# Pool waits for its last landings and resets its DMA state before the block ends, in a mixture-of-experts and linear-attention kernel

### What does this kernel compute?

```python
x = L0_attn_x                                    # (8, 1024, 128) fp32
xn = _layernorm(x, axis=-1)
# attention: q, k = elu(.)+1, k gated by a sigmoid, causal mask, divided by sum(q * cumsum(k))
# feed-forward:
scores = (einsum('btd,ed->bte', x, router_w) + router_b) / temp      # E = 8 experts
gates = _sinkhorn(scores)                                            # 3 iterations
topk_vals, topk_idx = jax.lax.top_k(gates, 2)
topk_gates = topk_vals / (sum(topk_vals) + 1e-8)
g = relu(einsum('btd,edf->btef', x, wg)); p = einsum('btd,edf->btef', x, wp)   # FF = 256
all_out = einsum('btef,efd->bted', g * p, wo)
expert_out = sum(take_along_axis(all_out, topk_idx) * topk_gates)
x = x + attention(xn) + feed_forward(xn)
```

### What does the change do?

```diff
@@ -615,6 +615,9 @@
                         ap=row(n)[:, k, TOKEN:TOKEN + 1].bitcast(U32), axis=0),
                         row(n)[:, k, BASE], None, bounds_check=last_token, oob_is_err=False)\
                         .then_inc(row_out[q], 16)
+            for n in range(2 * NE - NB, 2 * NE):
+                pool.wait_ge(row_out[n % NB], gone_after(n))
+            pool.dma_reset()
 
         @block.scalar
         def _(act):
```

### Where does the old version spend its time?

The page is one execution under the profiler, slowest core; times in us unless marked ns, Lnnn a source line. Parts: engine busy times, 40 slices in busy tenths (PEclk is TensorE's granted clock), DMA queues, the critical chain, the costliest instruction groups (busy, mean ns, idle before and its releaser), DMA issues.

```text
span 365.3 us, 8755 instructions
## 1 busy us (share of the span) xinstructions
PE 331.2 (91%) x2560; PEld 301.9 (83%) x2560; DVE 268.4 (73%) x726; ACT 236.1 (65%) x437; POOL 268.1 (73%) x364
## 2 busy tenths in 40 slices
PE   0788989879999999998999999999999999999980
PEld 0678748647888888876999999999899999999970
DVE  3898889998988888887576676567666667667640
ACT  2669854323767667566777775788677777777530
POOL 3496999975777776557577777777777777777773
PEclk9999999987999999999999999999999999999995
DMA  6999999999344342348599987617665565572110
GB/s 172 255 295 336 333 334 307 290 297 275 121 145 146 105 145 89 117 115 249 164 318 377 346 246 203 173 54 194 187 196 158 151 172 164 150 225 74 50 39 5
DMA packets 64189, 70.97 MB, mean 194 GB/s; under 512 B 6002, under 2 KB 59006, under 8 KB 64144
## 3 DMA queue, kind: packets, MB, share of 16 engines
q1 hardware_dynamic: 54016, 48.70, 49.0%
q0 software_dynamic: 8672, 21.19, 16.0%
q10 hardware_dynamic: 1456, 0.53, 0.7%
HBM read 28.54 MB, written 43.04 MB: 196 GB/s over the span
## 4 chain that ended last, share of the span: by engine, by line
PE 75%; DVE 12%; DMA 3%; issue 3%; POOL 2%; SPq 2%; ACT 2%; POOLq 0%; ACTq 0%; DVEq 0%
PE psum L1765 17%; PE psum L1750 8%; PE psum L1752 8%; PE psum L1751 8%; PE psum L1572 4%; PE psum L1654 4%; PE psum L1636 4%; DMA rows<-in_L_attn_x 3%; PE psum L1463 3%; PE psum L1516 2%; POOL out L614 2%; PE psum L1740 2%; PE psum L1554 2%; PE psum L1557 2%; PE psum L1519 2%
## 5 line engine op out<-in xcount | busy, mean ns | idle before, releaser
L592 POOL DMA_INDIRECT by_lower<-rows,slot_u x64 | 64.4, 1006 | 28.7 <-issue 18.4
L614 POOL DMA_INDIRECT out<-rows x70 | 68.9, 985 | 21.4 <-issue 16.5
L1750 PE MATMUL psum<-xT_high,w_now 128*128 128x256 f32 x256 | 77.1, 301 | 1.9 <-DVE xT_low L1387 1.1
L1765 PE MATMUL psum<-w_expert,hT 128*128 x560 | 75.4, 276 | 1.0 <-DVE hT L1396 0.7
L825 ACT ACTIVATE w_now<-w_split 128x1024 fp32r x63 | 66.7, 1059 | 14.7 <-PE psum L1752 14.7
L1751 PE MATMUL psum<-xT_low,w_now 128*128 128x256 f32 x256 | 71.6, 280 | 0.0
L1752 PE MATMUL psum<-xT_high,w_now 128*128 128x256 f32 x256 | 71.5, 279 | 0.0
L603 POOL DMA_INDIRECT by_upper<-rows x58 | 57.2, 987 | 17.7 <-issue 11.6
L1400 DVE TENSOR_TENSOR hT<-relu,psum 128x512 f32<-128x512 f32 x64 | 44.0, 688 | 35.5 <-ACT relu L844 18.0
L1765 PEld LDWEIGHTS psum<-w_expert,hT 128*128 128x128 f32 x560 | 68.7, 191 | 1.4 <-issue 1.3
L844 ACT ACTIVATE relu<-psum 128x512 f32<-128x512 f32 x64 | 38.2, 598 | 22.0 <-PE psum L1752 21.9
(11 more groups left out here) (277 smaller groups left out, 660.3 us busy)
## 6 DMA issues: line engine op xcount, KB each, us to landing
by_lower<-blank SPq DMA_DIRECT2D x1, 10140.0 KB, 34.4
by_upper<-blank SPq DMA_DIRECT2D x1, 10062.0 KB
rows<-by_upper SPq DMA_DIRECT2D x32, 258.0 KB, 3.0
rows<-by_lower SPq DMA_DIRECT2D x26, 260.0 KB, 4.3
rows<-in_L_attn_x SPq DMA_DIRECT2D x8, 512.0 KB, 9.8
lead_row<-by_lower SPq DMA_DIRECT2D x6, 260.0 KB
out<-rows POOLq DMA_INDIRECT x70, 2.5
w_expert<-in_L_ffn_wg SPq DMA_DIRECT2D x8, 128.0 KB, 2.5
```

The source lines that it names most:

```text
L592: pool.indirect_dma_start(by_lower, bass.IndirectOffsetOnAxis(ap=slot_u[:, t:t + 1], axis=0), rows[:, t, :], None)\
L614: pool.indirect_dma_start(out_rows, bass.IndirectOffsetOnAxis(ap=row(n)[:, k, TOKEN:TOKEN + 1].bitcast(U32), axis=0), row(n)[:, k, BASE], ...
L1750: pe.matmul(target, high, x_high, start=True, stop=False)
L1765: last = pe.matmul(psum[:, 4 + n % 2, k * D:(k + 1) * D], hT[:, n % 3, f, k * P:(k + 1) * P], weights, start=(f == 0), stop=(f == FB - 1))
```

### How fast was the old version?

| | before |
|---|---|
| median of 3 runs | 367.17 us |
| runs | 365.33 to 368.34 us |
| profiled execution: its own time | 365.33 us |
| profiled execution: span | 365.3 us |
| PE busy | 331.2 us (91%) |
| POOL busy | 268.1 us (73%) |
| scatters to `out` issued by Pool (L614) | 70, 985 ns each, 2.5 us from issue to landing |
| PEclk in 40 slices | 9 in nearly all, 5 in the last |

### What was predicted before the run?

It took TensorE to bound most of the span and Pool's drain at the block's closing to set the end: 3.9 - 0.7 (reset) - 0.4 (remaining drain) = 2.8 us off 367.2 us, giving 364.4 us, range 362.7 to 367.8 us.

### What happened to the run time?

Faster: a run takes 1.2% less time than it did.

| | before | changed |
|---|---|---|
| median | 366.25 us (4 runs) | 361.67 us (4 runs) |
| runs | 365.16 to 368.34 us | 361.17 to 362.36 us |
| ratio | | 0.9882, 95% interval 0.9849 to 0.9915 |
| profiled span | 365.3 us | 360.5 us |

The changed kernel is faster by 4.6 us in the medians and by 4.3 us by the ratio, whose interval allows 3.1 to 5.5 us. A gain of over 1%, which is what was measured, had been given a chance of 0.27.

A forecast was written before the change was run, and what follows sets the result against it.

The forecast's parts named there:

- What bounds the end: At the block's closing: Pool's DRAIN, 9.435 us, sets the end, with about 3.9 us of it after the last landing.
- The mechanism: At the block's end: resetting Pool's DMA record shrinks the drain's bookkeeping of scatters to about 0.39 us.
- Issued but not yet retired: In Pool's drain at the block's end: the scatters whose bookkeeping was supposed to make up its long tail.
- What bounds the stretch ahead of it: Before the tail: TensorE bounds the kernel over most of its span; only Pool and the DMA queues remain behind it.
- The price of reset and drain: Behind the last landing: reset 0.7 us by estimate, remaining drain 0.4 us, set against the 3.9 us.
- the prediction's own sum: At the kernel's tail: 3.9 - 0.7 - 0.4 = 2.8 us off.
- The bound that no gain above 3.9 us was possible: From the last landing to the drain's end: the most the change could save, 3.9 us (1.06%).
- The time it started from: Whole kernel before the change: 367.2 us, from which the 2.8 us were taken.
- The opposite case: After 361.1 us: fixed-table drain, roughly 5.1 us whole behind the reset; 1.9 us slower, 369.1 us; slower by over 1%: 0.08.

### Why was the prediction right in its mechanism and too small in its gain?

The main cause of the gain: at the end of the block Pool's drain worked for 5.14 us through a record of scatters that had already been issued, 0.081 us for each entry (62 to 63 entries by that price, of 204 scatters), and since it starts at the end of Pool's last issue, 1.2 us before the last landing, about 4 us of it stood alone on the path to the end. The reset clears the record in 0.29 us, and the drain behind it takes 0.045 us. From the last landing to the end of the span it was 4.2 us before and is 0.7 us now: 3.5 us of the 4.6 us between the medians.

**What bounds the end: right.** The prediction put the end on Pool's drain, between the last landing and the common barrier. (It also said that all engines but Pool had drained by 355.6 us; SyncE, which waits for the landings, drained at 361.3 us, and nothing hangs on that.) With that drain left out of the block and nothing else changed the kernel took 361.98 us, the same as with the reset alone (361.98 us).

**The mechanism: right, but not by the waits.** It expected the reset to shorten the drain's bookkeeping. With the reset alone the kernel had the whole gain (ratios 0.989 and 0.988 in two comparisons). With the waits alone it was no faster but somewhat slower (367.26 us against 365.5 us, ratio 1.0033 with an interval from 1.0000 to 1.0065), because the 5.14 us then began only behind the last landing. "Issued but not yet retired" has to be read as a record that Pool keeps, not as data on its way: behind 64 scatters that had all landed a drain took 5.27 us.

**What bounds the stretch ahead of it: incomplete.** The prediction called the kernel bound by TensorE over most of its span. From 179 to 355 us TensorE was busy for 99% of the time, but from 179.5 us on Pool issued its 140 scatters one per 1.29 us without a gap over 0.34 us, and ended last. A drain of 5.30 us put in front of them moved the end by 4.8 us.

**The price of reset and drain: too high; this is the step of the sum that failed.** The prediction took 3.9 us for the part of the drain behind the last landing, which was right, and set against it 0.7 us for the reset and 0.4 us for the drain that was left, 1.1 us. They took 0.29 + 0.045 = 0.34 us. With that the gain by the prediction's own sum would have been 3.6 us instead of 2.8 us; the tails give 3.5 us. The term is 0.76 us too high. Its figures were borrowed from another engine's drain and from a scatter's issue, which have nothing to do with the work of a clear. The bound that no gain above 3.9 us was possible holds for the tail, not for the difference of two medians, which also carries the spread of everything ahead of the tail.

**The time it started from: too high.** The gain was taken off 367.17 us, the median of three executions that themselves spread from 365.33 to 368.34 us. With one more the median was 366.25 us, 0.92 us less. Of the miss of 364.4 - 361.67 = 2.73 us these 0.92 us and the 0.76 us above are explained, and 1.05 us are not. By the many executions, 28 of the kernel before (365.52 us) and 16 of the changed one (361.23 us), the miss is 3.17 us: 1.65 us for the start, 0.76 us for the price and 0.76 us open. With the price alone put right the forecast would have been 363.6 us, which is still too high. The start, the larger of the two terms, is the bad luck of three executions and says nothing on the mechanism.

**The opposite case: half right.** It said that the drain might walk a fixed table and come whole behind the waits, 5.1 us. It does come whole behind them (5.14 us when Pool waits for the landings and does not reset), but the table is not fixed and the reset empties it. Its 369.1 us was never in reach with the reset in place.

**What is not settled.** In the three comparisons of the changed kernel the medians lie 4.3 to 4.6 us apart, and the ratios give 3.9 to 4.3 us, where the tails of the profiles give 3.5 us. All three intervals hold 3.5 us. In the pair of profiles the rest lay in the first half: Pool's first scatter of the two passes started at 179.51 us before and at 178.38 us in the changed kernel, and from there to the last one it was 179.4 and 179.3 us. This start moves between executions of the changed kernel as well (178.38, 176.93 and 177.47 us in three profiles), and it was at 177.86 us with the waits alone, which gained nothing. Executions of either kernel also differ in the granted clock. Of the kernel before, 12 executions had a mean clock of 0.988 or more (median 365.02 us) and 16 a lower one (366.49 us); of the changed one, 10 had 0.988 or more (361.18 us) and 6 a lower one (362.26 us). Class by class the difference is 3.8 and 4.2 us. So the unequal share of the classes explains some tenths of a microsecond; whether the remaining few tenths are chance was not shown.

### What carries over to other kernels?

Look behind the last landing: if Pool's DRAIN at the end of a block runs on after it, price it at its own length, from the end of Pool's last issue, and clear the record with a reset or leave that drain out where another engine already waits for every landing. What a record that is left uncleared costs a program that goes on behind such a block was not tried. A wait in front of such a drain without the clear only makes the end later, and a plain drain in the middle of a kernel in which Pool is busy costs its full length (5 us here). Forecast a change of one per cent as a difference, and do not take the median of three executions that spread over 3 us as the point to start from.

### What did the hardware show beyond that?

- A drain on Pool costs 0.06 us and 0.081 us for each DMA in the record, although all have landed: 0.143, 1.365, 5.274 and 9.277 us for 1, 16, 64 and 113 DMAs. In the kernel it took 5.14 us with every landing passed, and as long from the end of the last issue with the last landing still to come. Scatter or plain DMA, 16 or 128 rows, 128 or 260 columns, one or 19 semaphores: for up to 70 DMAs no difference over 0.02 us.
- The Trainium skill, on its page "VectorE: DVE Perf Modes", section "The DRAIN you can't avoid", has the drains that the runtime puts before and behind a kernel at about 12 ns on all five engines. That figure does not carry over to the drains at the end of the program's own block. Here they took 7 ns on SyncE, 0.39 us on VectorE and ScalarE, 0.56 to 0.60 us on TensorE, and 5.14 us on Pool.
- With one semaphore the record holds 113 scatters. Pool stood for 3.09 us instead of 0.30 us in front of the 114th and the record was then empty, so that the drain behind 114 scatters took 0.127 us. With 19 semaphores it was emptied earlier and without such a stall: by the price of an entry, after 95 of 140.
- A plain drain clears the record as the reset does: a second drain behind it took 0.034 us. The reset took 0.28 to 0.29 us, behind 64 scatters as behind an empty record; behind a record near 113 it was not tried.
- Pool, with no other engine at work, issued scatters of 128 columns one per 1.26 us (0.96 us and 0.30 us between two). In the kernel, beside all other engines, it was one per 1.29 us (0.98 us and 0.30 us between two). So there it ran near its own pace and hardly waited for the others.
